# Attention batches of a conditioned transformer block: a counted loop on five engines, or its bodies written out

## The chip, the cores and the metric

The kernel runs on one core of a Trainium2 chip. The metric is the device time of one execution in microseconds (us). The kernel before was executed three times: 2297.52, 2298.87 and 2300.8 us, so the median is 2298.87 us.

## What is computed

One transformer block over `x` of shape (8, 512, 576), eight batches of 512 tokens, with 16 heads of 36 and a hidden size of 2304. A condition vector per batch gives six modulation rows. Cut to what matters:

```python
mods = (silu(c) @ ada_w + ada_b)[:, None, :]
m0, m1, m2, m3, m4, m5 = jnp.split(mods, 6, axis=-1)
y = layer_norm(x) * (1 + m1) + m0
x = x + m2 * attention(y)        # softmax(q k^T / 6) v, then @ out_w + out_b
y = layer_norm(x) * (1 + m4) + m3
x = x + m5 * (gelu(y @ w1 + b1) @ w2 + b2)
```

Everything is float32. Each float32 product is made of two or three products of rounded parts (`_hi`, `_lo`).

## The kernel before, in words

The program has a part A, attention for the eight batches, and a part B, the MLP for the eight batches. Each of the five engines (SP for the DMA issues, POOL, ACT, DVE, PE) has a program of its own, and they meet only through semaphores whose counts are worked out from the batch number `b` and a place in the batch. Nothing waits at the end of a batch for all engines.

A batch of attention is 32 units (`UN`), two per head. In a unit PE computes one half of a head's transposed scores (`sct`, L1624), ACT takes the exponential (`e_f`, L988) and rounds it (`e_hi`, L996), DVE and POOL form the rest (`e_lo`, L1278 and L799), and one unit later PE multiplies with the values (`pv`, L1574). In between, each unit carries jobs from a table written by hand (`JOBS`): projections of the next batch (`P`, `V`, helper line L1416 and L1445), transposes, the output product of the batch before, and score tiles for row maxima (`scs`, L1487, reduced by DVE at L1104). Queries and keys pass through DRAM. SP brings them back as stacks of six DMAs (`load_stack`, L474, issues at L488), for two halves of each quarter of the heads; the halves of the last quarter of a batch are first read by PE in units 14 and 18. In SP's program the second of these stacks stands behind `store_res(b - 1, 2)` (L511), which waits for POOL, and the first behind `store_res(b - 1, 1)`, `load_next(b + 2)` (L599: eight DMAs of input rows and modulation) and a `write_chunk`.

`body(b, kind)` writes one batch into an engine's program. Batch 0 has the kind "first", batch 7 "last", and the others "mid". In the kernel before, SP, POOL and DVE run batches 1 to 5 as a loop at run time (`Fori(1, B - 2)`, L682, L839, L1329) and have batch 6 written out with `ln=False`, which leaves out the layer norm of a batch that does not exist and, on SP, `load_next`. ACT and PE run batches 1 to 6 as a loop (`Fori(1, B - 1)`, L1028, L1694). In a loop the batch number lives in a register, and semaphore counts and DRAM addresses are computed by register instructions. In a written-out body they are constants. Part B has loops of the same kind (L720, L859, L1056, L1380, L1753) that are not touched.

The body of PE's loop, reduced to its frame:

```python
for unit in range(UN):
    pe.wait_ge(sct_free, b * UN + unit + 1)
    # two matmuls of scores (L1624), then jobs of the table,
    # score tiles (L1487), and product(b, unit - 1) (L1574)
```

Of the kernel before, what the change touches and what calls it, by code (L numbers as in the profile page):

```python
# [24 lines left out]
B, T, D = 8, 512, 576  # L25
# [183 lines left out]
def conditioned_block(nc, x, cond_t, wqk, bqk, wv, bv, wo, bo, w1, b1, w2, b2, ada_w, ada_b, out):  # L209
# [257 lines left out]
    def _(sp):  # L467
# [211 lines left out]
                load_stack(b + 1, 1, 1, b * UN + 24)  # L679

        body(0, "first")
        with sp.Fori(1, B - 2) as b:  # L682
            body(b, "mid")
        body(B - 2, "mid", ln=False)
        body(B - 1, "last")
# [41 lines left out]
    def _(pool):  # L727
# [108 lines left out]
                    add_output(b, t, xt[:, t, :])  # L836

        body(0, "first")
        with pool.Fori(1, B - 2) as b:  # L839
            body(b, "mid")  # L840
        body(B - 2, "mid", ln=False)
        body(B - 1, "last")
# [22 lines left out]
    def _(act):  # L865
# [159 lines left out]
                    piece_high(N_W1)  # L1025

        body(0, "first")
        with act.Fori(1, B - 1) as b:  # L1028
            body(b, "mid")
        body(B - 1, "last")  # L1030
        act.wait_ge(at_hi_done, 2 * NT)
# [30 lines left out]
    def _(dve):  # L1062
# [263 lines left out]
                    transposed_low(t + 2)  # L1326

        body(0, "first")
        with dve.Fori(1, B - 2) as b:  # L1329
            body(b, "mid")  # L1330
        body(B - 2, "mid", ln=False)
        body(B - 1, "last")
# [53 lines left out]
    def _(pe):  # L1386
# [304 lines left out]
                    transpose_attn(t + 2)  # L1691

        body(0, "first")
        with pe.Fori(1, B - 1) as b:  # L1694
            body(b, "mid")
        body(B - 1, "last")
        pe.wait_ge(mm_full, len(PROLOGUE) + N_FIRST + N_MID * (B - 2) + len(in_order(JOBS["last"])))
# [91 lines left out]
```

## Time and profile before

| what | value |
|---|---|
| median of three executions | 2298.87 us |
| the profiled execution, its own time | 2298.93 us |
| its span, first to last instruction of the program | 2297.1 us |
| PE busy | 92% of the span |
| DVE / ACT / POOL busy | 49% / 45% / 19% |
| mean granted clock of TensorE | 0.974 |

All positions in the trace are us from the start of the span. Part A's 32-unit batches begin at about 130 us and end at about 1290 us, and part B follows. PE is the matmul side of TensorE, PEld its weight loads, and a name with q behind it (SPq, DVEq, PEldq) is an engine's sequencer, the part that reads the program, computes registers, branches and issues DMAs. PEclk is the granted TensorE clock, 1.00 for 2.4 GHz and 0.50 for 1.2 GHz. DMA queue q1 carries data, and q8 and q14 carry instructions.

### The profile page before, as it was taken

The page shows a single profiled execution, that of the slowest core. Times are in us where ns is not written, and L with a number is a line of the kernel's source. Part 1 is how long each engine was busy: PE and PEld are TensorE (multiplying, and loading weights), DVE is VectorE, ACT ScalarE, POOL GpSimd, SP SyncE. Part 2 cuts the span into 40 slices and gives each one's busy share as a digit, 9 for nine tenths or more (in the row PEclk, how much of TensorE's full clock was granted, in tenths as well). Part 3 has the DMA queues.
Part 4 walks back from the last instruction along what each step waited for, and adds up shares of the span by engine and source line. Part 5 has one row for each costly group of instructions (what it writes and reads, how often), then busy time and mean ns, then how long its engine had stood idle before and what let it go on. Part 6 is the DMA issues. An engine that isn't in the chain of part 4 may idle for free. (4 is left out here: it accounts for less than half of the span.)

```text
span 2297.1 us, 33641 instructions
## 1 busy us (share of the span) xinstructions
PE 2114.6 (92%) x11676; PEld 1741.1 (76%) x11676; DVE 1133.7 (49%) x1955; ACT 1031.0 (45%) x1329; POOL 444.6 (19%) x411
## 2 busy tenths in 40 slices
PE   5887989899998998999997699999999999999998
PEld 2455767676776777777775489898989898989897
DVE  3376767767767677677787622222222222222211
ACT  2155666656756666566666522323232323232321
POOL 0012323232233222322334301010101010101010
PEclk8999999999999999999999799999999999999999
DMA  8423433233233332342344230202020202010000
GB/s 255 153 73 102 129 92 119 93 118 119 87 115 106 119 101 89 120 125 81 119 138 137 76 119 1 73 1 72 0 72 0 72 0 72 0 53 19 27 25 21
DMA packets 118135, 189.17 MB, mean 82 GB/s; under 512 B 33450, under 2 KB 33450, under 8 KB 117468
## 3 DMA queue, kind: packets, MB, share of 16 engines
q1 hardware_dynamic: 117988, 187.30, 26.1%
q8 instruction: 81, 1.33, 0.2%
q14 instruction: 66, 0.54, 0.1%
HBM read 129.99 MB, written 56.74 MB: 81 GB/s over the span
## 5 line engine op out<-in xcount | busy, mean ns | idle before, releaser
L1104 DVE TENSOR_REDUCE rowneg<-scs 128x1 f32<-128x512 f32 x512 | 346.9, 684 | 302.1 <-PE scs L1487 300.5
L1342 DVE TENSOR_TENSOR h_lo<-g_f,h_hi 128x512 fp32r<-128x512 f32 x144 | 104.6, 726 | 695.3 <-ACT h_hi L1045 695.3
L1042 ACT ACTIVATE g_f<-mm,b_sb 128x512 f32<-128x512 f32 x144 | 99.1, 688 | 677.1 <-PE mm L1416 677.0
L988 ACT ACTIVATE e_f<-sct 128x1024 f32<-128x1024 f32 x256 | 260.7, 1018 | 154.9 <-PE sct L1624 154.9
L799 POOL TENSOR_TENSOR e_lo<-e_f,e_hi 128x512 fp32r<-128x512 f32 x128 | 168.7, 1318 | 749.2 <-ACT e_hi L996 749.2
L1416 PE MATMUL mm<-z_hi,w_hi 128*128 128x512 f32 x720 | 285.3, 396 | 3.7 <-DVE z_lo L1254 3.1
L1416 PE MATMUL mm<-z_lo,w_hi 128*128 128x512 f32 x720 | 284.5, 395 | 0.0
L1725 PE MATMUL pv<-w_piece,h_hi 128*128 128x256 f32 x1024 | 280.7, 282 | 0.9 <-DVE h_lo L1342 0.9
L996 ACT ACTIVATE e_hi<-e_f 128x1024 fp32r<-128x1024 f32 x256 | 270.8, 1058 | 7.2
L1278 DVE TENSOR_TENSOR e_lo<-e_f,e_hi 128x1024 fp32r<-128x1024 f32 (+1 forms) x256 | 269.8, 1054 | 4.4 <-ACT e_hi L996 4.3
L1487 PE MATMUL scs<-ks,qs 108*128 108x512 f32 x512 | 219.3, 435 | 35.0 <-DMA ks<-qk_scr 25.1
L1416 PE MATMUL mm<-z_hi,w_lo 128*128 128x512 f32 x576 | 227.8, 395 | 0.0
L1725 PEld LDWEIGHTS pv<-w_piece,h_hi 128*128 128x128 f32 x1024 | 193.0, 188 | 8.9 <-issue 1.8
L1624 PE MATMUL sct<-qs,ks 110*128 110x512 f32 x512 | 166.0, 406 | 24.4 <-issue 19.4
L1574 PE MATMUL pv<-e_lo,v_sb 128*74 128x512 f32 x512 | 164.3, 402 | 10.4 <-DVE e_lo L1278 9.0
L1574 PE MATMUL pv<-e_hi,v_sb 128*74 128x512 f32 x512 | 163.2, 400 | 4.0 <-DVE o_sum L1217 3.9
L1416 PEld LDWEIGHTS mm<-z_hi,w_hi 128*128 128x128 f32 x720 | 135.8, 189 | 32.6 <-DVE z_lo L1254 6.2
L1416 PEld LDWEIGHTS mm<-z_lo,w_hi 128*128 128x128 f32 x720 | 135.5, 188 | 25.7
L1416 PE MATMUL mm<-y_hi,wqk_hi 128*128 128x512 f32 x360 | 148.7, 413 | 5.0 <-DVE resid_tmp L1137 2.6
L731 POOL TENSOR_TENSOR rstd<-moments,eps_half 128x4 f32<-128x4 f32 x16 | 3.7, 230 | 744.1 <-DVE moments L1071 744.1
L943 ACT ACTIVATE pv_f<-pv 74x512 f32<-74x512 f32 x128 | 75.7, 592 | 159.8 <-PE pv L1574 159.6
L1728 PE MATMUL sct<-w_piece,h_hi 128*128 128x320 f32 x512 | 147.1, 310 | 0.0
(173 smaller groups left out, 4341.4 us busy)
## 6 DMA issues: line engine op xcount, KB each, us to landing
qk_scr<-dense SPq DMA_DIRECT2D x72, 512.0 KB, 3.0
qs<-qk_scr SPq DMA_DIRECT2D x192, 144.0 KB
ks<-qk_scr SPq DMA_DIRECT2D x192, 144.0 KB
xt<-in_x SPq DMA_DIRECT2D x36, 288.0 KB, 4.0
raw_w<-in_w SPq DMA_DIRECT2D x8, 1152.0 KB, 7.4
xn<-x SPq DMA_DIRECT2D x32, 288.0 KB, 6.4
xr<-x SPq DMA_DIRECT2D x32, 288.0 KB, 5.7
out_x<-xr SPq DMA_DIRECT2D x32, 288.0 KB, 2.1
```

Source lines behind the costliest of these rows:

```text
L799: pool.tensor_tensor(e_lo[:, 1, T:], e_f[:, 1, T:], f32(e_hi[:, 1, T:]), ALU.subtract).then_inc(elo_pool, 1)
L988: act.activation(e_f[:, unit % 2, :].rearrange("p (k t) -> p k t", k=2), sct[:, :, :], ACT.Exp, scale=SCALE).then_inc(sct_free, 1)
L996: act.activation(e_hi[:, unit % 2, :], e_f[:, unit % 2, :], ACT.Copy).then_inc(ehi_done, 1)
L1104: dve.tensor_reduce(rowneg[:, t, q * HQ + i:q * HQ + i + 1], scs[:, tile % 2, :], AX_X, ALU.max, negate=True).then_inc(scs_free, 1)
L1278: dve.tensor_tensor(e_lo[:, unit % 2, cols], e_f[:, unit % 2, cols], f32(e_hi[:, unit % 2, cols]), ALU.subtract).then_inc(elo_done, 1)
L1342: dve.tensor_tensor(h_lo[:, j % 2, :], g_f[:, j % 2, :], f32(h_hi[:, j % 2, :]), ALU.subtract).then_inc(s["h_done"], 1)
L1416: last = pe.matmul(acc, w(k), y(k), start=(k == 0 and n == 0), stop=(k == NK - 1 and n == 1))
L1487: pe.matmul(scs[:, tile % 2, :], qs[q % 2][0:3 * HD, i, t * P:(t + 1) * P], ks[q % 2][0:3 * HD, i, :], start=True, stop=True).then_inc(scs ...
L1574: last = pe.matmul(pv[h % 2][0:VW, :], v_sb[:, 2 * pair + kk, h, :], e[:, unit % 2, kk * T:(kk + 1) * T], start=(pair == 0 and kk == 0 and ...
L1624: last = pe.matmul(sct[:, kk, :], ks[q % 2][:, h % HQ, kt * P:(kt + 1) * P], qs[q % 2][:, h % HQ, :], start=True, stop=True)
L1725: pe.matmul(pair, lhs[:, j % 2, toks], w2_part(j, rhs)[:, 0:YA], start=(j == 0 and n == 0 and t % 2 == 0), stop=(j == NJ - 1 and n == 2), ...
L1728: last = pe.matmul(y_own[t][:, 0:YB], lhs[:, j % 2, toks], w2_part(j, rhs)[:, YA:D], start=(j == 0 and n == 0), stop=(j == NJ - 1 and n == 2))
```

## The change

On every engine the loop over the middle attention batches becomes a Python loop, so that `body` is written into the program once for each batch, with `b` a constant. The work, its order and the semaphores are the same. The loops of part B stay.

```diff
@@ SP @@
         body(0, "first")
-        with sp.Fori(1, B - 2) as b:
+        for b in range(1, B - 2):
             body(b, "mid")
         body(B - 2, "mid", ln=False)
@@ POOL @@
-        with pool.Fori(1, B - 2) as b:
+        for b in range(1, B - 2):
@@ ACT @@
-        with act.Fori(1, B - 1) as b:
+        for b in range(1, B - 1):
@@ DVE @@
-        with dve.Fori(1, B - 2) as b:
+        for b in range(1, B - 2):
@@ PE @@
-        with pe.Fori(1, B - 1) as b:
+        for b in range(1, B - 1):
             body(b, "mid")
         body(B - 1, "last")
```

## Rows read from the trace of the kernel before

**Rows 1.** The page: span, busy time by engine, share of lines in the last chain

```profile
span 2297.1 us, 33641 instructions
PE 2114.6 (92%) x11676; PEld 1741.1 (76%) x11676; DVE 1133.7 (49%) x1955; ACT 1031.0 (45%) x1329; POOL 444.6 (19%) x411
PE 41%; DVE 2%; issue 1%; ACT 1%; DMA 0%; POOL 0%; DVEq 0%; POOLq 0%; ACTq 0%
```

**Rows 2.** Windows, one for each batch 1, 2 and 6, from its first sct matmul

```profile
core 0: us, PE busy (x) PEld busy (x) DVE busy (x) ACT busy (x) POOL busy (x), PEclk, DMA share, GB/s
266.46:413.65 147.19, 134.44 (x735) 105.72 (x735) 109.78 (x194) 94.51 (x118) 47.78 (x45) 1.00 0.38 115
413.65:565.27 151.62, 138.37 (x734) 109.05 (x735) 106.46 (x188) 94.19 (x117) 45.66 (x43) 0.96 0.34 107
...
1014.76:1158.90 144.14, 136.30 (x734) 107.47 (x735) 100.37 (x172) 93.74 (x117) 42.28 (x39) 0.98 0.33 100
```

**Rows 3.** Windows of units 1 to 13: batch 1, then batch 6

```profile
272.26:333.56 61.30, 56.56 (x331) 45.45 (x330) 43.02 (x74) 42.29 (x55) 18.15 (x14) 1.00 0.35 104
...
1022.58:1083.85 61.27, 56.53 (x331) 45.44 (x330) 43.00 (x74) 42.29 (x55) 18.11 (x14) 1.00 0.29 89
```

**Rows 4.** Windows from unit 31 to the next batch's unit 1; first and last without back edge

```profile
264.00:272.26 8.26, 7.93 (x36) 5.39 (x34) 7.56 (x15) 5.38 (x7) 2.54 (x3) 1.00 0.84 223
406.97:421.62 14.65, 10.43 (x36) 7.15 (x34) 7.69 (x15) 5.36 (x7) 2.52 (x3) 0.77 0.49 146
...
859.17:871.86 12.69, 9.54 (x35) 6.44 (x34) 7.71 (x15) 5.36 (x7) 2.52 (x3) 0.87 0.46 145
...
1156.44:1164.34 7.90, 7.73 (x36) 5.31 (x35) 6.56 (x11) 5.38 (x7) 2.55 (x3) 1.00 0.73 222
sum 84.11, PE 65.26 PEld 44.59 DVE 52.62 ACT 37.59 POOL 17.69; mean PE 9.32 PEld 6.37 DVE 7.52 ACT 5.37 POOL 2.53
```

**Rows 5.** Windows of units 14 to 18 of batches 1, 2, 5 and 6, and all six's sum

```profile
333.56:358.61 25.05, 22.16 (x123) 17.56 (x122) 16.20 (x29) 13.34 (x16) 9.16 (x10) 1.00 0.36 113
482.95:510.09 27.14, 23.65 (x123) 19.03 (x122) 16.21 (x29) 13.34 (x16) 9.16 (x10) 0.94 0.33 104
...
933.22:960.61 27.39, 23.68 (x124) 19.03 (x123) 16.21 (x29) 13.34 (x16) 9.13 (x10) 0.94 0.32 102
1083.85:1108.09 24.24, 22.02 (x123) 17.50 (x122) 16.18 (x29) 13.34 (x16) 9.16 (x10) 1.00 0.23 72
sum 158.13, PE 138.87 PEld 111.22 DVE 97.23 ACT 80.03 POOL 54.89; mean PE 23.15 PEld 18.54 DVE 16.20 ACT 13.34 POOL 9.15
```

**Rows 6.** PE's timeline around the first back edge, with its idle time

```profile
408.90 0.69 PE L1574 MATMUL pv<-e_lo,v_sb 128*74 128x512 f32 x2 [0.16 <-DVE e_lo L1278]
413.65 1.21 PE L1624 MATMUL sct<-qs,ks 110*128 110x512 f32 x2 [4.06 <-issue]
```

**Rows 7.** Branches of the loops by line: ns min/median/max; L1753 is part B's

```profile
L1694 PEldq COMPARE_BRANCH  x6: 83/3498/4397, 409.0 to 1158.5; - x6
L1329 DVEq COMPARE_BRANCH  x5: 55/63/63, 410.0 to 1012.0; - x5
L1753 PEldq COMPARE_BRANCH  x6: 83/215/240, 1569.8 to 2168.8; - x6
```

**Rows 8.** What PE waited for in batches 1 to 6: us, times, longest

```profile
PE sct L1624 <- issue: 17.5, 5, 4.2
PE scs L1487 <- DMA ks<-qk_scr: 14.4, 11, 2.2
```

**Rows 9.** SP's timeline: unit 18's stack, batch 1 (loop), then 6 (written out)

```profile
346.60 0.38 SPq L511 DMA_DIRECT2D x<-res  x1
...
349.18 1.21 SPq L488 DMA_DIRECT2D ks<-qk_scr  x3
...
1096.04 0.36 SPq L511 DMA_DIRECT2D x<-res  x1
...
1097.76 1.21 SPq L488 DMA_DIRECT2D ks<-qk_scr  x3
```

**Rows 10.** Instruction packets on q8: 266 to 408.9 us, then 413 to 560.5 us

```profile
q8 instruction: 7, 0.11, 0.4%
...
q8 instruction: 8, 0.13, 0.4%
```

## The prediction

> **What bounds the kernel now.** I began with the page. PE is busy for 92% of the span and carries nearly all of the chain that ended last, and no other engine passes 49% [rows 1]. So a change that touches no computation can only pay where PE stands still or runs at a lower clock. The windows by batch come next. Every middle batch has the same 734 or 735 matmuls, yet batch 1 takes 147.19 us, batch 2 takes 151.62 and batch 6 takes 144.14 [rows 2]. The reader should see that the difference is not in the work. The six sum to 892.4 us, from 266.46 to 1158.90.
>
> I then cut each batch at its units. Units 1 to 13 take 61.30 us in batch 1 and 61.27 in batch 6, at full clock [rows 3], and the batches between lie in the same band. Two places differ. One is the passage from one batch into the next [rows 4], the other is units 14 to 18 [rows 5].
>
> The passage without a back edge takes 8.26 us (batch 0 into 1, where the loop is entered from above) or 7.90 us (batch 6 into 7, where it is left). With a back edge it takes 12.69 to 14.65 us for the same 35 or 36 matmuls [rows 4]. The timeline shows what is inside: PE ends its last values product and begins the next scores after 4.06 us of idle time that no data ended, labelled issue [rows 6]. The branch of PE's loop itself lasted 4.40 us at most, with a median of 3.50, and 0.08 us where it fell through [rows 7]. The list of waits has five such idle stretches, 17.5 us together [rows 8]. After the stall the granted clock of these windows is 0.77 or 0.87 where the two straight passages have 1.00 [rows 4]: part of the matmuls then ran at the level of 1.2 GHz, after an engine that had stood for 3 to 4 us.
>
> **Step 1: five back edges go.** The windows give the whole price of one, stall and slow clock together. All seven passages sum to 84.11 us. Without the two straight ones (8.26 and 7.90) the five taken back edges have 67.95 us. Written out, each should take what batch 0 into 1 took, 8.26 us, so 5 x 8.26 = 41.30 and the gain is 26.65 us. The other straight passage would make it 28.5. I take 26.65, because 8.26 is the passage into a middle body with the same jobs. The loops on the other engines do not hide another cost here. DVE's branch is short [rows 7], and what DVE, ACT and POOL lose at the edge lies beside PE's stall; since all five loops go, none is left to be late next. What is late next is the ordinary dependence on exponentials that both straight passages already contain.
>
> **Step 2: units 14 to 18.** PE waits here for two stacks of keys from DRAM, 14.4 us in eleven waits over six batches [rows 8]. In batches 2 to 5 these windows have a clock of 0.94 where batches 1 and 6 have 1.00 [rows 5]: the wait is followed by a slow stretch. Their four windows sum to 158.13 - 25.05 - 24.24 = 108.84 us, 27.21 each. Batch 1 is entered straight and runs the same loop program in 25.05. Batch 6, which SP, DVE and POOL have written out already, takes 24.24, but it also lacks `load_next`, so it is a bound and no model. SP's part can be read off: from the result store to the end of the last key issue a loop body needs 346.60 to 350.39, 3.79 us, the written-out one 1096.04 to 1098.97, 2.93 us [rows 9]. Stacks would be issued up to 0.86 us earlier behind a late release. The landing may take part of that back, since the transfer itself must still run. I take 24.7 us for batches 1 to 5, which is batch 1 less 0.35, and 24.24 for batch 6. The gain is 0.35 + (108.84 - 4 x 24.7) = 10.4 us. The ends are batch 6's value everywhere, 12.7 us, and no gain at all, if the waits at these units drop the clock as before.
>
> **Step 3: register instructions go.** In the loops each semaphore count and address is computed by the sequencers. On DVE, POOL and SP this cost the path nothing in units 1 to 13: batch 6 has them written out and takes 61.27 against 61.30 [rows 3]. The cover is PE's own queue of matmuls in front of the waits. PE and ACT still compute in that batch, so for these two the trace has no answer. Bounds: nothing, and 0.5 us a batch, if some ten waits between the engines each get shorter by about 0.05 us, 3 us in all. I take nothing, by the nearest rows [rows 3].
>
> **Step 4: more program text.** A looped body already brings its code in again each time: batch 1 has 7 packets on PE's instruction queue and batch 2 has 8 [rows 10]. Straight text asks for no more for PE. ACT and POOL, whose short bodies may have stayed resident, will now fetch too. Batch 1's window ran over these fetches at full clock and with no idle time labelled issue inside it, so I put this at nothing. The cover is the lead of the prefetch; if it were gone, every page would cost up to what a back edge stalls.
>
> **Sum.** 26.65 + 10.4 = 37.0 us off. The sum is made against the profiled execution, 2298.93 us, with 1.8 us around its span that stay; the median of 2298.87 differs by 0.06. That gives 2261.9 us.
>
> [...] The branch rows give up to 4.40 us [rows 7]. [...]
>
> **The rivals.**
>
> Rival A, the slow stretches stay. The waits for key stacks at unit 18 remain and the clock drops after them as often as before. For it: only two of six batches were spared. Against it: these two are the one entered straight and the one with the faster SP. It gives 4 x (27.21 - 25.05) = 8.6 us back, so 2270.5 us. Chance 0.13.
>
> Rival B, part B's loop loses its place. Its taken branch costs PE at most 0.24 us [rows 7], so its body stays resident. Longer text in front moves where it lies in the pages. If it no longer fitted, its five back edges would cost what part A's cost, 26.65 us together, and the result would be 2288.6 us. Against it: part B's body is shorter than part A's. Chance 0.05.
>
> Rival C, no change. The branch record may contain a wait that is due anyway, for exponentials or row maxima, and these would end no sooner in straight text. [...] Against it: the two straight passages need the same data and take 8 us [rows 4]. Chance 0.04. [...]
>
> Rival D, slower. Straight code streams for five engines at once, and a page lands after PE wants it. Its place is each of some 7 page crossings in each of six batches, 42 in all. The price of a page that comes wholly late is the smallest of the five stalls, about 3 us (3.50 is the median branch [rows 7]). At 3 us each the kernel would take 2261.9 + 126 = 2388 us. It decides from 37.0 / 42 = 0.9 us a page upwards. Against it: batch 1 crosses 7 such packets with no idle time of this label [rows 8, 10]. Chance 0.03.
>
> **How the numbers follow.** The forecast has the remaining chance, 0.75. Its own range is 2299 less 26.65 to 28.5, less 8 to 12.7, less 0 to 3: 2255 to 2264. The last batch and the prologue have slow clock stretches of their own, whose place shifts with the phase; each of the differing stretches above was worth about 2 us, and I allow two either way or some 4. The low end is therefore about 2252. The high end takes in rival A with a little over, 2273. Rivals B, C and D are outside, 0.12 in all. A measurement of this kernel can tell about 0.2%, 4.6 us, from no change. The forecast and rivals A and B are all faster by more: 0.93. Within 0.2% is C, 0.04, and slower is D, 0.03.
>
> **What would show it.** In the profile after, there is no branch of L1694, L1329 or L682. The windows from unit 31 to unit 1 all take about 8.3 us at a clock of 1.00. PE's waits have no 3 to 4 us labelled issue in front of `sct`. Units 14 to 18 take 24 to 25 us in most batches, and units 1 to 13 still about 61.3. Register instructions are gone from part A, and q8 still has about 7 packets a batch. The prediction is wrong if idle time labelled issue appears inside the straight bodies, if part B's batches get longer, or if a passage stays above 10 us because something other than code ended the wait.

## The result, and the profile after

The changed kernel took 2267.49 us, median of four executions (2260.61 to 2271.43). The kernel before, four executions on the same chip, took 2299.84 us (2297.52 to 2301.24). The ratio is 0.9857, with a 95% interval of 0.9831 to 0.9883, so it is faster by 1.4%. The forecast was 2261.9 us, in a range of 2252 to 2273. Five more executions of the changed kernel in a later comparison had a median of 2266.32.

The profiled execution took 2260.61 us and is the shortest of the first four. The page of its profile has these lines, which answer to [rows 1].

```profile
span 2258.8 us, 30557 instructions
PE 2098.4 (93%) x11676; PEld 1729.1 (77%) x11676; DVE 1128.4 (50%) x1955; ACT 1032.4 (46%) x1329; POOL 444.9 (20%) x411
...
q8 instruction: 65, 1.06, 0.2%
q14 instruction: 40, 0.33, 0.0%
```

The engines' operations have the same counts. What went are 3084 sequencer instructions (33641 less 30557). Between the starts of batches 1 and 7 the instruction packets fell too, before first and then after:

```profile
q8 instruction: 52, 0.85, 0.4%
q14 instruction: 51, 0.42, 0.2%
...
q8 instruction: 36, 0.59, 0.3%
q14 instruction: 26, 0.21, 0.1%
```

In the middle batches PE's busy time fell by 16 us (821.75 to 805.32) although its work is the same, and their granted clock rose from 0.98 to 1.00: fewer matmuls ran at the lower clock.

The passages from unit 31 to unit 1, in the windows of [rows 4], with three of the seven shown:

```profile
265.82:274.04 8.22, 7.88 (x35) 5.47 (x34) 7.55 (x15) 5.37 (x7) 2.54 (x3) 1.00 0.77 221
407.48:415.70 8.22, 7.88 (x36) 5.47 (x34) 7.57 (x15) 5.38 (x7) 2.54 (x3) 1.00 0.78 233
...
1120.65:1128.48 7.83, 7.66 (x35) 5.40 (x34) 6.47 (x11) 5.37 (x7) 2.55 (x3) 1.00 0.75 234
sum 57.26, PE 55.08 PEld 38.23 DVE 51.80 ACT 37.61 POOL 17.80; mean PE 7.87 PEld 5.46 DVE 7.40 ACT 5.37 POOL 2.54
```

All seven now look like the two straight ones of before, at a clock of 1.00. Their sum fell by 84.11 - 57.26 = 26.85 us. Units 14 to 18 of batches 1, 5 and 6, in the windows of [rows 5], and then units 1 to 13 of batch 1, as in [rows 3]:

```profile
335.22:359.21 23.99, 22.14 (x123) 17.57 (x122) 16.00 (x29) 13.40 (x16) 9.12 (x10) 1.00 0.33 107
...
903.25:930.33 27.08, 23.66 (x124) 18.93 (x122) 16.10 (x29) 13.39 (x16) 9.07 (x10) 0.94 0.35 105
1048.11:1072.30 24.19, 21.97 (x123) 17.49 (x122) 16.02 (x29) 13.40 (x16) 9.12 (x10) 1.00 0.25 77
sum 148.27, PE 134.00 PEld 106.66 DVE 96.10 ACT 80.38 POOL 54.62; mean PE 22.33 PEld 17.78 DVE 16.02 ACT 13.40 POOL 9.10
...
274.04:335.22 61.18, 56.39 (x331) 45.44 (x330) 42.75 (x74) 42.45 (x55) 18.22 (x14) 1.00 0.36 108
```

The sum of units 14 to 18 fell by 158.13 - 148.27 = 9.86 us. One batch of six still had the slow stretch (0.94), where four had it before. The rest of the span is closed by coarser windows. Part B of the kernel before comes first, and then, of the changed kernel, batch 0, batches 1 to 6, batch 7 and part B:

```profile
1330.95:2170.66 839.71, 833.74 (x4956) 749.41 (x4957) 200.05 (x351) 220.56 (x326) 62.10 (x50) 1.00 0.12 37
...
129.96:268.27 138.31, 120.02 (x562) 88.31 (x563) 103.55 (x183) 90.02 (x108) 30.59 (x32) 0.94 0.33 102
268.27:1123.11 854.84, 805.32 (x4406) 636.90 (x4406) 630.16 (x1117) 566.38 (x703) 272.70 (x256) 1.00 0.36 112
1123.11:1253.57 130.46, 105.24 (x513) 76.83 (x512) 99.56 (x158) 87.88 (x102) 53.52 (x45) 0.88 0.41 129
...
1296.63:2132.38 835.75, 829.97 (x4956) 745.34 (x4957) 200.37 (x351) 220.75 (x326) 62.14 (x50) 1.00 0.12 37
```

The six middle batches went from 892.44 to 854.84 us, 37.6 us less, of which about 1 us is in the units between the two places. The first batch (136.81 us before) and the last (128.92 before) grew by 1.5 us each. Part B, from its first product to the start of its last batch, went from 839.71 to 835.75 us although nothing in it was changed. Those 4.0 us belong to no step of the change, and the section on the hardware comes back to them.

### The profile page after: what moved, and what is told of

Read it like the earlier page. It is cut to its first block and busy times, and to the rows that moved or that the text cites. A ratio compares the mean times of both kernels' runs of the same rounds, so it can differ in the third digit from the quotient of the medians.

```text
span 2258.8 us, 30557 instructions
## 1 busy us (share of the span) xinstructions
PE 2098.4 (93%) x11676; PEld 1729.1 (77%) x11676; DVE 1128.4 (50%) x1955; ACT 1032.4 (46%) x1329; POOL 444.9 (20%) x411
## 5 line engine op out<-in xcount | busy, mean ns | idle before, releaser
L1728 PE MATMUL scs<-w_piece,h_hi 128*128 128x320 f32 x512 | 145.6, 306 | 0.0
```

Of the source, the lines that this page charges most:

```text
L1728: last = pe.matmul(y_own[t][:, 0:YB], lhs[:, j % 2, toks], w2_part(j, rhs)[:, YA:D], start=(j == 0 and n == 0), stop=(j == NJ - 1 and n == 2))
```

## The experiments

Three theories competed. By theory 1 the stall is PE's own: its loop does not stay in its instruction memory, and at a taken branch PE waits for its code and then runs on at a lower clock. By theory 2 every engine's edge stalls it, and PE's hid the others. Theory 3 puts the cost on the register arithmetic of all engines.

**PE alone written out.** The kernel before with one edit:

```diff
-        with pe.Fori(1, B - 1) as b:
+        for b in range(1, B - 1):
```

> Only PE's loop is written out; SP, POOL, ACT and DVE keep theirs. Theory 1 (the stall is PE's own: at a taken branch its next instructions are not at hand): most of the gain comes from PE alone, the passages from unit 31 to unit 1 take 8.3 to 9 us at a clock of 1.00, and the time is 2264 to 2272 us. Theory 2 (every engine's back edge stalls it, and DVE's, 4 us between its branch and its next instruction in the kernel before, was only hidden behind PE's): DVE's late start then holds PE's score tiles and row maxima, the passages take 10 to 12.5 us, and the time is 2275 to 2290 us. Theory 3 (what counts is the register arithmetic of all engines): about a fifth of the gain, above 2290 us.

Measured: 2273.53 us (2266.91 to 2279.09), ratio 0.9876 (0.9846 to 0.9907). The median lies 1.5 us above theory 1's bound and below the ranges of the other two. The trace is of the longest of the four executions (2279.09 us). The sums of the passages and of units 14 to 18:

```profile
sum 57.35, PE 55.59 PEld 37.77 DVE 48.72 ACT 37.60 POOL 16.25; mean PE 7.94 PEld 5.40 DVE 6.96 ACT 5.37 POOL 2.32
...
sum 161.47, PE 141.61 PEld 113.71 DVE 97.18 ACT 79.95 POOL 54.88; mean PE 23.60 PEld 18.95 DVE 16.20 ACT 13.32 POOL 9.15
```

The passages are as short as with everything written out, with four loops still in place. Theory 2 falls here. Units 14 to 18 gained nothing, though (161.47 against 158.13). In this trace five of the six had a clock of 0.88 to 0.94, one more than before, so PE's straight text does not spare these units their slow stretches.

**All but PE written out.** SP, POOL, ACT and DVE have their bodies written out, and PE keeps its loop.

> The reverse: only PE keeps its loop, the other four are written out. Theory 1: the five passages with a back edge still take 12.5 to 14.7 us and PE's branch 3.3 to 4.4 us; units 14 to 18 gain up to 2 us a batch from SP's straight text; 2284 to 2297 us. Theory 2 gives a gain at the passages too, since DVE is ready sooner: they would take 10 to 12 us and the time would be 2275 to 2284 us. Theory 3: 2268 to 2280 us.

Measured: 2287.59 us (2286.55 to 2291.73), ratio 0.9944 (0.9927 to 0.9961). Its sums in the same order, with one passage in front:

```profile
408.00:423.86 15.86, 9.82 (x36) 6.41 (x35) 7.64 (x15) 5.39 (x7) 2.52 (x3) 0.89 0.51 166
...
sum 86.80, PE 65.54 PEld 44.25 DVE 52.18 ACT 37.73 POOL 17.68; mean PE 9.36 PEld 6.32 DVE 7.45 ACT 5.39 POOL 2.53
...
sum 150.26, PE 135.59 PEld 108.01 DVE 95.93 ACT 80.33 POOL 54.50; mean PE 22.60 PEld 18.00 DVE 15.99 ACT 13.39 POOL 9.08
```

It is the mirror image: the passages gained nothing (86.80 against 84.11), and units 14 to 18 gained 7.9 us. The median lies in theory 1's range and outside those of theories 2 and 3. The two parts are 26.7 and 12.6 us by their medians, 39.3 together, where both at once gave 32.4 and, in the later comparison, 35.4. Their intervals are wide enough (some 7 us for the first part and 4 us for the second, either way) that these runs do not tell a sum from a small overlap.

**DVE's loop alone put back** into the changed kernel.

> The changed kernel with DVE's loop alone put back (batches 1 to 5). Theory 1: DVE's stall of some 4 us at its back edge is partly covered, because DVE's branch is reached with three to four instructions still queued; passages 8.3 to 9.5 us, 2262 to 2275 us. Theory 2: passages 10 to 12.5 us at the five edges, 2275 to 2290 us, with PE idle on DVE's row maxima in units 0 and 1 of the next batch.

Measured: 2266.11 us (2263.08 to 2269.92), ratio 0.9859 (0.983 to 0.9887). That is the changed kernel's time. DVE's timeline around its first back edge, whose branch stands at 412.2 us and lasts 0.06 us:

```profile
413.91 1.17 DVE L1077 TENSOR_SCALAR xt<-xt,moments,rstd 128x576 f32<-128x576 f32 x2
416.45 0.69 DVE L1104 TENSOR_REDUCE rowneg<-scs 128x1 f32<-128x512 f32 x1 [1.37 <-issue]
```

DVE does stall, and the trace labels it issue. The branch row is short, but the sequencer's next instruction starts only 4.0 to 4.8 us after it at the four back edges (the fifth branch leaves the loop). It had reached the branch with about 3 us of work queued, so DVE itself stood for 1.37 us here, 1.2 to 2.0 us over the four edges, in a place with slack. The passages' sum is 57.25 us. In these runs an edge cost what its engine had not queued ahead of it, and it cost the kernel something on the engine that bounds, PE.

**Only the place of PE's loop moved.** The kernel before with all its loops, and in PE's program, ahead of `pe.wait_ge(s_cond, 4)`:

```diff
+        for _ in range(120):
+            pe.sem_inc(pad, 1)
```

> The kernel before, all loops kept, with 120 semaphore increments that nobody waits for put into PE's program ahead of its first matmul, while it waits for its input (120 x 0.05 us = 6 us of an idle stretch). It only moves where PE's loop lies in its instruction pages of 256 instructions. PE's body of 1648 instructions counted in the trace begins some 200 instructions into a page before, so that it touches 8 pages; moved by 120 it begins near 60 and touches 7. If what stalls PE is that the first page has been replaced by the one prefetched behind the last, the branches now take under 0.3 us, q8 has no packets in the second to sixth round of the loop, and the passages take under 10 us unless DVE's own edge (theory 2) holds them at 10 to 12.5; 2264 to 2290 us. If a taken branch of a long loop costs PE 3 to 4 us wherever it lies, nothing changes: 2296 to 2303 us.

The count of the expectation can be followed. A q8 packet is 1.33 MB / 81 = 16.4 KB, and where part B is first passed one comes for every 255 of PE's instructions (2550 over the ten packets from 1332.1 to 1548.8 us), which agrees with pages of 256. From one branch to the next PE passes 1648 instructions, 1468 loads and matmuls and 180 of the sequencer, which is 6.4 pages. Whether they touch 7 or 8 depends on where they begin. Two stalls shown under the control below give the place: the loop begins about 208 instructions into a page in the kernel before (208 + 1648 is 7.25 pages, so 8 are touched) and, 120 later, about 72 into one here (6.7 pages, 7 touched).

Measured: 2270.87 us (2266.13 to 2278.38), ratio 0.9875 (0.984 to 0.991). The branch of PE's loop (L1697 here), the q8 packets of batches 1 to 6, and the passages, first back edge and sum:

```profile
L1697 PEldq COMPARE_BRANCH  x6: 76/208/238, 421.8 to 1136.8; - x6
...
q8 instruction: 6, 0.10, 0.0%
...
419.81:428.06 8.25, 8.09 (x36) 5.38 (x34) 7.42 (x14) 5.37 (x7) 2.39 (x3) 1.00 0.55 177
...
sum 57.34, PE 56.03 PEld 37.65 DVE 50.72 ACT 37.66 POOL 16.91; mean PE 8.01 PEld 5.38 DVE 7.25 ACT 5.38 POOL 2.42
```

All six packets came in the loop's first round, none in the five that follow, against 52 over the same six batches before, where every round brought them again. The branch takes 0.21 us instead of 3.50. With every loop kept, and 120 instructions more, the passages gained as much as from writing out PE (57.34 and 57.35 us). That the medians agree too is in part chance. The increments were not free: a semaphore instruction on PE lasts 51 ns in the trace (that is the expectation's 0.05 us), but the 120 stood 0.15 us apart, from 0.8 to 19.0 us, and the first matmul began at 19.30 us instead of 10.70. Batch 0 begins 4.1 us later than before and takes 142.6 us instead of 136.8. Units 14 to 18, which the edit does not touch, gained 4.9 us, with one slow stretch instead of four:

```profile
sum 153.19, PE 134.29 PEld 106.74 DVE 97.25 ACT 79.95 POOL 54.81; mean PE 22.38 PEld 17.79 DVE 16.21 ACT 13.33 POOL 9.14
```

The taken branch as such is nearly free (0.21 us). What cost 5.3 us an edge was a loop whose pages had to be fetched again: with packets in every round the taken branches lasted 3.33 to 4.40 us, without them 0.21 to 0.24. Here seven touched pages were passed five more times with no packet.

**Control: the same edit with 20 increments.**

> Control for the kernel with 120 increments: the same edit with 20 of them. PE's loop then still begins some 220 instructions into a page and touches 8 pages. By the theory of pages nothing changes: branches of 3.3 to 4.4 us, 8 to 9 packets a batch on q8, 2295 to 2304 us. If added instructions in PE's prologue helped for another reason, it would be faster by 10 us or more.

Measured: 2307.18 us (2299.11 to 2314.8), ratio 1.0016 (0.9997 to 1.0035). The median is 3 us above what was expected, and not to be told from no change. Its branches, a place just after its last back edge, and the like place behind the first back edge of the kernel in which PE alone kept its loop:

```profile
L1697 PEldq COMPARE_BRANCH  x6: 83/3890/4615, 413.9 to 1169.3; - x6
...
1020.12 0.72 PE L1627 MATMUL sct<-qs,ks 110*128 110x512 f32 x2 [3.61 <-issue]
...
1025.83 0.59 PE L1417 MATMUL mm<-y_lo,wqk_hi 128*128 128x512 f32 x1 [2.50 <-issue]
...
422.58 0.50 PE L1487 MATMUL scs<-ks,qs 108*128 108x512 f32 x1 [2.13 <-issue]
```

The stalls are back, and 52 packets came over the six batches as before, so it was not the presence of added instructions that helped. The third row is a second stall, 2.50 us in the middle of a projection, 28 instructions behind the branch. The kernel with only PE's loop kept has one of 2.13 us, the last row, 48 instructions behind its first branch. They lie 20 instructions apart, just as the 20 increments moved the loop, which is what the end of a page would do: PE reached it before the next page had arrived. These two places are where the 228 and 208 instructions into a page come from (256 less 28 and less 48). The stall came at one of the five edges in each kernel. Here the second packet behind the last branch started 6.0 us after the first, against 3.0 to 3.3 us at the other four edges, and there 8.7 us after it against 5.8 to 6.9. Why these packets were late is open. The two passages took 17.86 and 15.86 us.

**The changed kernel once more.**

> The changed kernel once more, unaltered, for its spread: its first four executions lay between 2260.6 and 2271.4 us, and the traced one was the shortest. Theory S (the spread is made of short stretches at 1.2 GHz that follow waits of 1 to 2 us, of which a run has more or fewer): median 2264 to 2270 us, single runs 2259 to 2275; in this trace units 1 to 13 again take 61.2 us and the passages 8.25 us in every batch, and what differs from the first trace lies in units 14 to 18, in the first and in the last batch, each time with a granted clock under 1.00. If instead the passages or the straight code vary (fetches that come late now and then), the difference is found there, with idle time labelled issue.

Measured: 2266.32 us (2262.27 to 2268.33), ratio 0.9843 (0.9828 to 0.9859). Passages 57.33 us, units 1 to 13 367.29 us in sum against 367.21 in the first trace: straight code repeats to 0.1 us. Batch 0 took 136.6 us and batch 7 130.0. So the 1.5 us by which the first batch had grown is spread and no price of the change, while of the last batch's 1.5 us 1.1 remain. Units 14 to 18 had no slow stretch in this run:

```profile
sum 145.84, PE 132.56 PEld 105.35 DVE 96.03 ACT 80.33 POOL 54.62; mean PE 22.09 PEld 17.56 DVE 16.01 ACT 13.39 POOL 9.10
```

Theory S holds for them, but it was incomplete: this trace has 5.4 us more in part B than the first.

**SP's loop alone put back** into the changed kernel.

> The changed kernel with SP's loop alone put back (batches 1 to 5). If SP's register instructions between its DMA issues are what made units 14 to 18 longer (up to 0.86 us a stack), these units go back to 25 to 27 us in batches 1 to 5 and the time is 2269 to 2277 us, close to the kernel in which PE alone was written out. If it is the others' register instructions, units 14 to 18 stay at 24 to 25 us and the time at 2264 to 2270 us. The passages stay at 8.3 us in both cases.

Measured: 2270.50 us (2265.29 to 2271.73), ratio 0.9863 (0.9847 to 0.988), 4 us above the changed kernel in the same comparison, with ranges that overlap. Units 14 to 18 took 24.84, 25.01, 24.67, 27.19 and 25.81 us in the five looped batches, 151.58 in all. In the two traces of the changed kernel, the same five batches at full clock took 23.95 to 24.93. So SP's register instructions account for about 0.6 us a batch, and the rest is how often the clock drops. That frequency does not go by SP's loop alone. With the loop, the traces have four such batches of six (before), five (PE alone written out), six (20 increments), one (120 increments) and one (here). Without it they have one and none (the changed kernel), two (DVE's loop back) and two (PE's loop kept). How much of it is SP's doing these runs cannot tell.

**SP's order changed.** The changed kernel, with the stack for unit 18 issued ahead of the store that waits for POOL:

```diff
             neg_rows(b, 2)
+            load_stack(b, 3, 1, b * UN + 8)
             if kind != "first":
                 store_res(b - 1, 2)
             else:
                 write_chunk(b + 1, 1)
-            load_stack(b, 3, 1, b * UN + 8)
```

> The changed kernel with one order altered in SP's program, in all eight batches: the stack that PE reads from unit 18 on is issued ahead of the result store that waits for POOL (in the first batch ahead of a write of queries and keys). If SP's place in the queue is what makes PE wait in unit 18, the stack goes out some 4 us sooner, the wait of 1.4 to 2.2 us there disappears with the slow stretch behind it, units 14 to 18 take 22.7 to 23.3 us in every middle batch instead of 24 to 27, the first and the last batch lose 2 to 5 us each, and the median is 2247 to 2258 us with a spread under 6 us. If the stack is held by something else (the sct of unit 15, its own chunks in DRAM, the transfer), nothing or under 3 us is gained.

Measured: 2235.43 us (2233.95 to 2242.9), ratio 0.9716 (0.9697 to 0.9735). That is below the expectation by 12 us. SP's timeline in batch 1, PE's waits for key stacks over the whole attention part, and units 14 to 18 of batch 1 with the sum:

```profile
336.02 1.21 SPq L488 DMA_DIRECT2D ks<-qk_scr  x3
341.01 0.37 SPq L511 DMA_DIRECT2D x<-res  x1
...
PE scs L1487 <- DMA ks<-qk_scr: 0.6, 1, 0.6
...
328.87:351.47 22.60, 21.76 (x123) 17.43 (x122) 15.92 (x29) 13.40 (x16) 9.14 (x10) 1.00 0.35 114
...
sum 136.68, PE 130.98 PEld 104.81 DVE 95.50 ACT 80.42 POOL 54.80; mean PE 21.83 PEld 17.47 DVE 15.92 ACT 13.40 POOL 9.13
```

In the order of [rows 9] the keys went out behind the store. Here they leave 5 us ahead of it. The waits for key stacks, 25.1 us in thirteen waits over the whole kernel before, are down to 0.6 us. The middle batches lost 11.7 us against the first trace of the changed kernel (854.84 to 843.1), as expected. The first batch lost 7.9 us and the last 7.0, where 2 to 5 each were expected: each had waited over 5 us for a key stack (5.6 and 5.3 in the changed kernel), and these waits are gone. This kernel beats both others.

**The same order in the kernel before,** with all loops.

> The kernel before, all loops kept, with SP's new order alone (the stack for unit 18 ahead of the result store). It sets the price of the loops apart from the waits of units 14 to 18. If loops and stack order are independent, units 14 to 18 fall to 23 to 24.5 us at a clock of 1.00, the five passages with a back edge keep their 12.7 to 14.7 us, and the time is 2235.4 us (the written-out kernel with this order) plus 5 x 5.3 to 5.9 for the edges and 0 to 6 for SP's register instructions: 2262 to 2271 us. If the wait for the stack only moves the time around (PE catches up after an edge, or the slow stretches come back elsewhere), it is above 2275 us.

Measured: 2270.84 us (2268.28 to 2274.45), ratio 0.9861 (0.9832 to 0.989), inside the range of the first theory. Its first back edge, the passages' sum and that of units 14 to 18:

```profile
401.61:415.84 14.23, 9.78 (x36) 6.74 (x35) 7.71 (x15) 5.36 (x7) 2.52 (x3) 0.76 0.50 150
...
sum 84.64, PE 64.23 PEld 43.98 DVE 52.62 ACT 37.57 POOL 17.66; mean PE 9.18 PEld 6.28 DVE 7.52 ACT 5.37 POOL 2.52
...
sum 138.82, PE 131.39 PEld 104.85 DVE 96.64 ACT 80.02 POOL 54.98; mean PE 21.90 PEld 17.48 DVE 16.11 ACT 13.34 POOL 9.16
```

Loops and order are independent within the spread. The order is worth 32.8 us with loops and 30.9 without. By the medians of two comparisons made on different chips, the loops are worth 35.4 us here. Of these 27.3 are at the passages (84.64 less the 57.30 of the written-out kernel with this order).

## Why the prediction was right

**Step 1, the back edges.** 26.65 us were forecast and 26.85 measured. The windows by units gave the price of stall and slow clock together, and the two straight passages gave what would remain. The run with PE alone written out shows that it is PE's edge, and the moved loop shows that it is its code. Of the prediction's two reasons for leaving the other engines out, one held more strongly than put: their loss lies beside PE's, and DVE's edge costs nothing even when PE's is gone. The other, that DVE's branch is short, was a misreading: behind a branch row of 0.06 us, DVE's sequencer stood for some 4 us.

The prediction read the 7 and 8 packets of batches 1 and 2 as a looped body that brings its code in again each time. The moved loop shows that this goes by where the body lies: its 1648 instructions stayed when they touched 7 pages.

**Step 2, units 14 to 18.** 10.4 us were forecast and 9.86 measured in the first trace, 12.3 in the second (158.13 less 145.84). The value taken, 24.7 us a batch, was batch 1's less 0.35. What came were two cases, 24.0 to 24.9 at full clock and 27.1 with a slow stretch, whose mean over batches 1 to 5 is 24.8, so that the closeness is in part luck. The way from the result store to the last key issue became 2.92 us in batch 1, as forecast, and the runs support it for about 0.6 us a batch. That it also ends the slow stretches is not shown: with SP's loop kept, two traces had one of six and three had four to six. What ended all of them was the issue ahead of the store. Rival A, that the slow stretches stay, came true for one batch of six in one trace and for none in the other.

**Step 3, register instructions.** Forecast nothing. Units 1 to 13 went from 367.86 to 367.21 us over six batches and units 19 to 30 from 290.24 to 289.92, so 1 us in all. SP's between its DMAs are the exception the step did not name, although step 2 had counted them.

**Step 4, more text.** Nothing, as forecast, but the forecast had the amount wrong. PE's packets were to stay at 7 a batch and ACT and POOL were to fetch more. They fell to 6 a batch on q8, and on q14, which brings the other engines' code, from 51 to 26 (51 too with PE alone written out, 26 with only PE's loop kept). The written-out code has fewer instructions, and PE's pages are fetched once each. Between 268 and 1123 us none of the matmul side's idle time is labelled issue, and rival D, late pages in straight code, is refuted for this kernel. The late page of the control is the case in which it can happen: behind a taken branch. Rival B did not occur: part B's branch stayed at about 0.25 us at most in all traces read, although the text in front of it grew. Its round is 1448 instructions, 5.7 pages, and such a round touches 7 pages at most wherever it begins.

**The size of the total.** The traced execution, 2260.61 us, is 1.3 us under the forecast, and the median is 5.6 above. That the trace came so close has luck in it: the steps gave 37.6 us where 37.0 were forecast, the first and the last batch took 3.0 back, and part B, for which nothing was forecast, gave 4.0. The sum was made from one trace of before, and the spread of the changed kernel's nine executions, 2260.6 to 2271.4, is wider than 4 us allowed for either way. Part of it has a source outside the change, in part B. What an execution of 2268 to 2271 us holds was not traced, since both traces of this kernel fell on short ones. The range stated held.

## What to carry to other kernels

Divide the trace at the kernel's own repeats, compare a round that follows a back edge with one that is entered straight, and read the branch row of the engine that bounds. If it shows microseconds (3.3 to 4.4 here) and instruction packets come in every round, its code is being fetched again. Then write it out, or move it by a fraction of a page: all the gain at PE's edges came with 120 idle instructions, though these had a price of their own ahead of the loop. On DVE the branch row stayed short (0.06 us) in spite of a stall, so there the gap to the sequencer's next instruction has to be read. And look behind any wait that ends in a DMA for what its issue stood behind in the queue; one line moved in SP's program was worth as much as the five loops.

## What the runs showed of the hardware

PE's loop of 6.4 pages was served without a single packet when it touched 7 pages and refetched in each round when it touched 8 (44 packets in five rounds before, about 9 a round). Part B's loop, 5.7 pages, brought none in the rounds after its first. That an eighth touched page costs the first its place, as the expectation of the moved loop has it, is the author's inference: the runs show 7 and 8 pages touched, not which page is replaced.

The granted clock is read at two levels, 1.00 and 0.50. In the kernel before, at 0.50, products of 128x512 began 0.427 us apart (415.68 to 418.66 us) and products of 128x288 0.240 us apart (504.63 to 507.27 us), 1.2 columns a ns in both. By this, at a column a cycle, 0.50 is an estimated 1.2 GHz and 1.00, its double, 2.4. The starts at 1.00 were 0.23 and 0.133 us apart (419.09 to 420.48 and 422.33 to 423.93 us), 2.2 columns a ns, so 2.4 itself was not measured.

Part B, unchanged, runs its batches at one of two paces. Two batches of the changed kernel's first trace, then one of the second:

```profile
1417.02:1535.87 118.85, 118.22 (x711) 106.04 (x708) 28.08 (x52) 30.52 (x46) 8.68 (x7) 1.00 0.11 36
1773.98:1894.27 120.29, 119.47 (x711) 107.44 (x708) 28.18 (x53) 30.52 (x46) 8.66 (x7) 1.00 0.11 34
...
1532.34:1652.68 120.34, 119.52 (x711) 107.47 (x710) 28.18 (x53) 30.50 (x46) 8.66 (x7) 1.00 0.11 34
```

The granted clock reads 1.00 in both, the work is the same, and the slower one is busy for 1.25 us longer with matmuls and 1.4 us longer with weight loads. From start to start a batch takes 118.9 to 119.1 us or 120.1 to 120.3. Of part B's batches 1 to 6 the kernel before had four at the slow pace, the changed kernel's first trace one and its second all six. Three slow batches fewer account for most of the 4.0 us of the result. Five more, less 1.0 us in part B's first batch, make the 5.4 us between the two traces. Over seven batches this could move a run by an estimated 9 us. Its cause is open. A difference of a few us between single traces of this kernel must be checked against part B before it is given to a change in part A.
